# A recurrent kernel on one core: own weight loads ahead of the waits, and spare matmuls between the steps

## The chip, the cores and the metric

The kernel runs on one core of a Trainium2 chip. The metric is the device time of one execution in microseconds (us). Engines are named as in the profile: PE is TensorE's matmul, PEld its weight load, DVE VectorE, ACT ScalarE, POOL GpSimd, SP SyncE.

## What is computed

The input is 4 sequences of 1024 steps with 128 features. All of the reference acts along features or along time, so it can be streamed tile by tile:

```python
x = x + 0.5 * _L0_ffn_ref(_layernorm(x), w_up, w_down)      # "pre": ternary weights, gelu
x = x + _L0_attn_ref(_layernorm(x), Wi, bi, Wh, bh)         # recurrence, below
x = x + 0.5 * _L0_ffn_ref(_layernorm(x), w_up, w_down)      # "post"
x = x + 0.5 * _L1_ffn_ref(_layernorm(x), ...)               # cap = 4 // 16 = 0: a layer norm
x = x + _L1_attn_ref(_layernorm(x), guides)                 # "traj": window of 8 steps
x = x + 0.5 * _L1_ffn_ref(_layernorm(x), ...)               # "last"

def step(h, xt):                                            # the recurrence, 1024 times
    h_new = jnp.tanh(xt + h @ Wh.T + bh)
    return (h_new, h_new)
```

The recurrence is the serial part: each of the 1024 values of h (4 columns of 128 numbers, one for each sequence) needs the one before it.

## The kernel before, in words

**Tiles and slots.** A tile is 32 time steps of the 4 sequences, so 128 columns; there are 32 tiles (`TILES`). Each tile of the recurrence has 32 slots k (`STEPS`), one for each time step. Every engine runs the same nest, tile r by slot k, and in each slot it does its part of one recurrent step and then a piece of other work, the fill. The order is written out by hand: `fill(r, par, k)` of each engine says what is done in slot k. Tile r = -1 is the head (the first tile's pre stage and the preparation of the weights), and after the last tile a tail runs the remaining stages without a recurrence (`after_recurrence`).

**One recurrent step.** h is kept as a float16 guess and a low part. For step k:
- PE, `ahead_step`: waits for `near` (h_near of step k-1, on ACT), then the four-column matmul ZP<-h_near with the weights `wh_low`, then three four-column matmuls Z<-guess with the three bfloat16 parts of Wh (`wh_parts`).
- PE, `low_step`: waits for `hlo` (on DVE), then the four-column matmul Z<-h_lo with `wh_low`, which makes Z complete.
- ACT, `foresee`: guess = tanh(ZP). ACT, `step`: HF = tanh(Z) in float32, then h_near = tanh(Z) in float16.
- DVE, `step`: h_lo = HF - guess.

Every matmul carries its own weight load, which comes right before it and behind its wait.

**The fills on PE.** Slot by slot: the transposes of 128 x 128 float32, 8 `up` matmuls of 128 columns for each of the two feed-forward stages (slots 7 to 9, 11 and 13), 8 `down` matmuls of 128 columns for each (12, 14, 18, 21), 4 `gram` matmuls of 256 columns for each (15, 16, 22, 23), the products with Wi (26, 27), the window and the guides (1, 19, 28). Slots 2, 4, 6, 10, 20, 25 and 29 to 31 have none. In the program fill k-1 stands behind the step of slot k, so what is issued between step k and step k+1 is fill(k-1).

**PSUM.** Z has two banks of 512 float32 columns, Z[0] and Z[1], used by turns of the tile; only columns 0 to 127 of each hold sums.

**Head.** PE first waits for the identity (`in_id`), then sums absolute weights, transposes, and waits for the ternary weights (`tern`) that DVE makes (`ternary_weights`, then `recurrent_weights` for `wh_low` and the parts).

Lines that the steps touch: L852 is the helper `mm` of all plain matmuls, L913 the transpose, L383, L384 and L390 the three tanh of ACT, L470 the subtraction on DVE.

Of the kernel before, what the change touches and what calls it, by code (L numbers as in the profile page):

```python
# [22 lines left out]
P = 128  # L23
# [15 lines left out]
LO = 2048.0  # L39
SHIFT_SLOT = 8  # L40
TAIL_DELAY = 6


def build(nc, x, wup_t, wdown_t, wi_t, wh_t, b_i, b_h, guides, ln_g, ln_b, ident32, ident16, diag_mask,
          window_mats, window_eps, out):
    ctx = ExitStack()
    with ctx:
        def sb(name, shape, dt=fp32):
            return ctx.enter_context(nc.sbuf_tensor(name, shape, dt))

        def bank(name, dt=fp32):
            return ctx.enter_context(nc.psum_tensor(name, [P, 512], dt))
# [6 lines left out]
        up_w = sb("up_w", [P, FF], fp16)  # L59
        down_w = sb("down_w", [P, BLOCKS * D], fp16)  # L60
        wh_parts = sb("wh_parts", [P, 3, P], bf16)
        wh_low = sb("wh_low", [P, P], fp16)
# [3 lines left out]
        ones16 = sb("ones16", [P, P], bf16)  # L66
# [36 lines left out]
        h_lo = [sb(f"h_lo{i}", [P, P], fp16) for i in range(2)]  # L103
        h_near = [sb(f"h_near{i}", [P, P], fp16) for i in range(2)]
# [42 lines left out]
        Z = [bank("Z0"), bank("Z1")]  # L147
        HF = bank("HF")
        U = [bank("U0"), bank("U1")]
        ZP = bank("ZP")  # L150
# [6 lines left out]
        S = {}  # L157
# [15 lines left out]
        z_ready, h_ready, hlo_ready = S["z"], S["h"], S["hlo"]  # L173
        near_ready, zp_ready, guess_ready = S["near"], S["zp"], S["guess"]
# [11 lines left out]
        def stages(r, only=None):  # L186

            if only:
                return tuple(only == s for s in ("pre", "first", "traj", "last"))
            if isinstance(r, int):  # L190
                return (r + 1 < TILES, 0 <= r - 1 < TILES, 0 <= r - 2 < TILES, 0 <= r - 3 < TILES)
            return True, True, True, True

        def after_recurrence():


            placed = [(k, TILES, "first", k) for k in range(STEPS)]
            for k in range(STEPS):
                late = TAIL_DELAY if k > SHIFT_SLOT else 0
                placed.append((k, TILES, "last", k))  # L200
                placed.append((k + late, TILES, "traj", k))
                placed.append((STEPS - 1 + TAIL_DELAY + k, TILES + 1, "last", k))
                placed.append((STEPS - 1 + late + k, TILES + 1, "traj", k))
                placed.append((2 * STEPS - 1 + TAIL_DELAY + k, TILES + 2, "last", k))
            rank = {(TILES, "first"): 0, (TILES, "last"): 1, (TILES, "traj"): 2, (TILES + 1, "last"): 3,
                    (TILES + 1, "traj"): 4, (TILES + 2, "last"): 5}
            return [(r, stage, k) for _, r, stage, k in sorted(placed, key=lambda e: (e[0], rank[e[1], e[2]]))]
# [7 lines left out]
        def _(sp):  # L215
            def moves(r, par, k, only=None):
                _, _, traj, last = stages(r, only)

                n_b, n_c, shifted = r - 1, r - 2, r - 2
                row, col = (r - 3) * P, (r - 3) * D  # L220
                if k == 7 and traj:
                    p = par
                    after(sp, "emb", n_b)
                    sp.sem_inc(S["passed_sp"], 1)
                    after(sp, "diff", shifted)
                    sp.dma_start(emb_before[BATCH:P, :], emb[p][0:P - BATCH, :]).then_inc(S["shift"], 16)
                    if r == 2:
                        sp.dma_start(emb_before[0:BATCH, :], emb[p][0:BATCH, :]).then_inc(S["shift"], 16)
                    else:
                        sp.dma_start(emb_before[0:BATCH, :], emb[1 - p][P - BATCH:P, :]).then_inc(S["shift"], 16)  # L230
                if k == 15 and last:
                    after(sp, "x6", n_c)
                    sp.sem_inc(S["passed_sp"], 1)
                    sp.dma_start(out[bass.ds(row, P), :], X[:, bass.ds(col, D)]).then_inc(S["stored"], 16)
# [615 lines left out]
        def _(pe):  # L850
            def mm(dst, stationary, moving, start, stop):
                return nc.tensor.matmul(dst, stationary, moving, start=start, stop=stop, skip_group_check=True)  # L852

            def before(par, k):

                end = BATCH * k if k else P
                return par if k else 1 - par, slice(end - BATCH, end)

            def input_copy(r, k):

                if r == 0:
                    pe.wait_ge(S["xi16"], 1)
                else:
                    pe.wait_ge(guess_ready, r * STEPS)
                return mm(ZP[:, 0:P], id16[:], xi16[:], True, False)

            def ahead_step(r, par, k):

                cols = slice(BATCH * k, BATCH * k + BATCH)
                side, last = before(par, k)  # L870
                pe.wait_ge(near_ready, r * STEPS + k)
                mm(ZP[:, cols], wh_low[:], h_near[side][:, last], False, True).then_inc(zp_ready, 1)
                for part in (2, 1, 0):
                    mm(Z[par][:, cols], wh_parts[:, part, :], guess[side][:, last], False, False)

            def low_step(r, par, k):

                cols = slice(BATCH * k, BATCH * k + BATCH)
                side, last = before(par, k)
                pe.wait_ge(hlo_ready, r * STEPS + k)  # L880
                mm(Z[par][:, cols], wh_low[:], h_lo[side][:, last], False, True).then_inc(z_ready, 1)

            def up(s, n, i):

# [30 lines left out]
            def biases(par):  # L915
                mm(Z[1 - par][:, 0:P], bias_rows[:], ones16[:], True, False)
# [14 lines left out]
            def fill(r, par, k, only=None):  # L931

                pre, first, traj, last = stages(r, only)
# [14 lines left out]
                    done.then_inc(S["win"], 1)  # L948
                if k == 3 and pre and r > 0:
                    if r == 1:  # L950
                        pe.wait_ge(S["ones16"], 1)
                        pe.wait_ge(S["biased"], 1)
                    biases(par)
                if k == 5 and pre:
# [66 lines left out]
                if r == -1 and k in (4, 5):  # L1021
                    i = k - 4
# [13 lines left out]
                if r == 0 and k == 27:  # L1036
                    pe.wait_ge(S["gprep"], 11)
                    pe.wait_ge(S["xnlo"], 2)
                    nc.tensor.transpose(A[:, 0:GUIDES], gwork[:], id32[0:GUIDES, 0:GUIDES]).then_inc(S["gpe"], 1)

            def turn(r, par, k):
                opening = r == 0 and k == 0
                if opening:
                    pe.wait_ge(S["in_i16"], 16)
                    input_copy(r, k).then_inc(zp_ready, 1)
                elif k == 0 and not (r == -1):
                    input_copy(r, k)
                if r == 1 and k == 0:
                    pe.wait_ge(S["in_c"], 32)
                if not opening and not (r == -1):  # L1050
                    ahead_step(r, par, k)
                    low_step(r, par, k)
                if k:
                    fill(r, par, k - 1)

            pe.wait_ge(S["in_id"], 16)
            for r in range(-1, TILES):
                for k in range(STEPS):
                    turn(r, r % 2, k)
            for r, stage, k in after_recurrence():  # L1060
                fill(r, r % 2, k, stage)
# [64 lines left out]
```

## Time and profile before

| | us |
|---|---|
| median of 3 runs | 719.97 (719.94 to 720.27) |
| the profiled execution's own time | 719.85 |
| its span, first to last instruction | 718.1 |
| PE busy | 557.5 (78%), 7139 matmuls |
| PEld busy | 368.0 (51%) |
| DVE busy | 546.6 (76%) |
| ACT busy | 496.4 (69%) |
| POOL busy | 326.4 (45%) |

The page has a chain of work that ended last: PE holds 54% of the span in it, ACT 27%, DVE 11%. A matmul's busy time is from its start to its modelled end, and matmuls overlap, so the start-to-start distance of equal matmuls tells what each one occupies. DMA plays no part behind the first 20 us.

### The profile page before, as it was taken

How to read it: one execution, taken by the hardware profiler on the slowest of the kernel's cores; microseconds unless marked ns; L12 is line 12 of the kernel's file. 1: busy time of each engine (PE TensorE's matmuls, PEld its weight loads, DVE VectorE, ACT ScalarE, POOL GpSimd, SP SyncE). 2: the span in 40 equal slices, each digit the busy share in tenths (PEclk: the TensorE clock that was granted, in tenths of full speed). 3: DMA queues.
4: the chain of work that ended last, by engine and by line, in shares of the span. 5: the costliest groups of instructions: out<-in, count | busy, mean ns of one | idle time of the engine just before them, and what ended most of it. 6: DMA issues, size and time to landing. Idle time of an engine off the chain costs nothing.

```text
span 718.1 us, 22270 instructions
## 1 busy us (share of the span) xinstructions
PE 557.5 (78%) x7139; PEld 368.0 (51%) x7139; DVE 546.6 (76%) x3208; ACT 496.4 (69%) x3650; POOL 326.4 (45%) x595
## 2 busy tenths in 40 slices
PE   3677888888888888888888888888888888888631
PEld 2455555555555555555555555555555555555410
DVE  5456887777888877777888777788877778887664
ACT  1577777777777777777777777777777777777610
POOL 2243444455444444554444445544454554444342
DMA  6000000000000000000000000000000000000000
GB/s 189 7 2 5 7 5 10 9 10 9 10 5 8 7 10 9 10 9 10 5 6 9 10 10 9 10 9 7 5 10 9 10 9 10 5 8 8 9 9 11
DMA packets 15594, 9.10 MB, mean 13 GB/s; under 512 B 1330, under 2 KB 15348, under 8 KB 15476
## 3 DMA queue, kind: packets, MB, share of 16 engines
q1 hardware_dynamic: 15476, 7.67, 3.8%
q8 instruction: 56, 0.92, 0.5%
q14 instruction: 62, 0.51, 0.2%
HBM read 3.48 MB, written 2.10 MB: 8 GB/s over the span
## 4 chain that ended last, share of the span: by engine, by line
PE 54%; ACT 27%; DVE 11%; issue 5%; POOL 1%; DMA 0%; SPq 0%; POOLq 0%; DVEq 0%
PE ZP L852 13%; PE U L852 12%; PE Z L852 11%; ACT guess L390 8%; PE DN L852 8%; PE TA L913 6%; ACT HF L383 6%; ACT h_near L384 5%; PE TA L852 4%; ACT pre_g_parts L399 2%; DVE v L709 2%; DVE h_lo L470 1%; ACT v_hi L394 1%; ACT xn_hi L394 1%; ACT pre_g L404 1%
## 5 line engine op out<-in xcount | busy, mean ns | idle before, releaser
L390 ACT ACTIVATE guess<-ZP 128x4 f16<-128x4 f32 x1024 | 177.7, 174 | 159.6 <-PE ZP L852 151.7
L852 PE MATMUL ZP<-h_near,wh_low 128*128 128x4 f16 x1023 | 192.6, 188 | 113.5 <-ACT h_near L384 105.8
L852 PEld LDWEIGHTS ZP<-h_near,wh_low 128*128 128x128 f16 x1023 | 107.3, 105 | 289.9 <-ACT h_near L384 248.4
L470 DVE TENSOR_TENSOR h_lo<-HF,guess 128x4 f16<-128x4 f32 x1024 | 162.9, 159 | 105.5 <-ACT HF L383 92.5
L852 PE MATMUL Z<-guess,wh_parts 128*128 128x4 f16 x3069 | 225.9, 167 | 0.0
L852 PE MATMUL Z<-h_lo,wh_low 128*128 128x4 f16 x1023 | 178.4, 174 | 0.1
L852 PEld LDWEIGHTS Z<-guess,wh_parts 128*128 128x128 bf16 x3069 | 176.1, 110 | 0.0
L384 ACT ACTIVATE h_near<-Z 128x4 f16<-128x4 f32 x1024 | 172.8, 169 | 0.0
L383 ACT ACTIVATE HF<-Z 128x4 f32<-128x4 f32 x1024 | 161.8, 158 | 1.4 <-PE Z L852 0.2
L852 PEld LDWEIGHTS Z<-h_lo,wh_low 128*128 128x128 f16 x1023 | 106.1, 104 | 1.3
L311 POOL TENSOR_TENSOR n_r<-n_mv,p_mhalf 128x1 f32<-128x1 f32 x64 | 34.9, 545 | 129.1 <-DVE n_mv L490 129.1
L305 POOL TENSOR_TENSOR pre_g_parts<-pre_g,pre_g_parts 128x256 f16<-128x256 f32 x64 | 43.4, 679 | 27.9 <-ACT pre_g L404 27.9
L305 POOL TENSOR_TENSOR post_g_parts<-post_g,post_g_parts 128x256 f16<-128x256 f32 x64 | 42.9, 671 | 5.3 <-ACT post_g L404 2.7
L311 POOL TENSOR_TENSOR post_rms<-post_ss,p_half 128x1 f32<-128x1 f32 x32 | 17.4, 543 | 52.9 <-DVE post_junk L517 52.9
L852 PE MATMUL DN<-down_w,pre_g_parts 128*128 128x128 f16 x256 | 37.6, 302 | 1.6 <-POOL pre_g_parts L305 1.6
L852 PE MATMUL U<-down_w,post_g_parts 128*128 128x128 f16 x256 | 37.6, 303 | 1.5 <-POOL post_g_parts L305 1.5
L852 PE MATMUL DN<-pre_g_parts 128*128 128x256 f16 x128 | 37.5, 398 | 0.0
L852 PE MATMUL U<-post_g_parts 128*128 128x256 f16 x128 | 37.5, 398 | 0.0
L852 PE MATMUL U<-pre_a_lo,up_w 128*128 128x128 f16 x128 | 36.8, 314 | 0.0
L311 POOL TENSOR_TENSOR e_r<-e_mv,p_mhalf 128x1 f32<-128x1 f32 x32 | 18.5, 578 | 39.9 <-DVE e_mv L484 39.9
L311 POOL TENSOR_TENSOR ln_r<-ln_mv,p_mhalf 128x1 f32<-128x1 f32 x32 | 17.4, 543 | 39.9 <-DVE ln_mv L484 39.9
L852 PE MATMUL U<-pre_a_hi,up_w 128*128 128x128 f16 x128 | 33.8, 291 | 1.7 <-DVE up_w L748 1.7
(194 smaller groups left out, 1395.8 us busy)
## 6 DMA issues: line engine op xcount, KB each, us to landing
result<-X SPq DMA_DIRECT2D x32, 64.0 KB, 1.6
emb_before<-emb SPq DMA_DIRECT2D x32, 62.0 KB
X<-x SPq DMA_DIRECT2D x3, 512.0 KB, 7.2
emb_before<-emb SPq DMA_DIRECT2D x32, 2.0 KB
X<-x SPq DMA_DIRECT2D x1, 448.0 KB, 3.9
w<-w_up_t SPq DMA_DIRECT2D x1, 256.0 KB, 2.7
w<-w_down_t SPq DMA_DIRECT2D x1, 256.0 KB, 3.1
wmats<-window_mats SPq DMA_DIRECT2D x1, 192.0 KB, 4.8
```

The source lines that it names most:

```text
L305: nc.gpsimd.tensor_tensor(f["g_parts"][:, b, 1, :], f["g"][:, half * 256:half * 256 + 256].rearrange("p (b c) -> p b c", b=2), f["g_parts" ...
L311: nc.gpsimd.tensor_tensor(dst, src, exponent, ALU.pow).then_inc(S[made], 1)
L383: nc.scalar.activation(HF[:, cols], Z[par][:, cols], ACT.Tanh).then_inc(h_ready, 1)
L384: nc.scalar.activation(h_near[par][:, cols], Z[par][:, cols], ACT.Tanh).then_inc(near_ready, 1)
L390: nc.scalar.activation(guess[par][:, cols], ZP[:, cols], ACT.Tanh).then_inc(guess_ready, 1)
L394: nc.scalar.activation(dst, src, ACT.Copy, scale=scale).then_inc(S[made], 1)
L399: nc.scalar.activation(F[s]["g_parts"][:, 2 * half:2 * half + 2, 0, :], U[half][:, 0:256].rearrange("p (b c) -> p b c", b=2), ACT.Gelu)
L404: nc.scalar.activation(F[s]["g"][:, half * 256:half * 256 + 256], U[half][:, 0:256], ACT.Gelu).then_inc(S[s + f"g{half}"], 1)
L470: nc.vector.tensor_tensor(h_lo[par][:, cols], HF[:, cols], guess[par][:, cols], ALU.subtract).then_inc(hlo_ready, 1)
L709: nc.vector.scalar_tensor_tensor(v[:, 0:D], A[:, 0:D], c2[:], vn[:], ALU.mult, ALU.add)
L852: return nc.tensor.matmul(dst, stationary, moving, start=start, stop=stop, skip_group_check=True)
L913: nc.tensor.transpose(T, src, id32[:]).then_inc(S[made], 1)
```

## The change

It does four things.

1. A new helper `loaded` issues a matmul without a weight load. In `ahead_step` and in `low_step` the load of `wh_low` is now an instruction of its own that stands ahead of the wait, and the matmul behind the wait has no load.
2. `LOW_SPARE` puts one spare matmul behind the low step of slots 1 to 27: 384 columns in twelve of them, 128 in fifteen. It uses the weights `wh_low` that are in the array and the moving data `up_w`, and writes into columns 128 to 511 of the Z bank of the other tile, which nobody reads.
3. `IDLE` puts a load of `wh_low` and a spare matmul of 256 columns behind the fill in slots 3, 5, 7, 11, 21 and 26.
4. In the head there are 40 matmuls of 128 columns on `ones16` ahead of the wait for the identity, and 14, 14, 28 and 8 more in slots 7, 13, 24 and 26 of tile -1 (`HEAD_SPARE`).

```diff
+IDLE = (3, 5, 7, 11, 21, 26)
+LOW_SPARE = {k: 384 for k in (2, 3, 4, 5, 6, 7, 11, 18, 20, 21, 25, 26)}
+LOW_SPARE.update({k: 128 for k in (1, 8, 9, 10, 12, 13, 14, 15, 16, 17, 19, 22, 23, 24, 27)})
+HEAD_SPARE = {7: 14, 13: 14, 24: 28, 26: 8}
...
+            def loaded(dst, stationary, moving, start, stop):
+
+                return nc.tensor.add_instruction(mybir.InstMatmult(
+                    name=nc.get_next_instruction_name(), start_tensor_calc=start, stop_tensor_calc=stop,
+                    ldweights=False, bass_skip_group_check=True, tile_size=(P, P), tile_position=(0, 0),
+                    engine=nc.tensor.engine, ins=[nc.tensor.lower_ap(moving), nc.tensor.lower_ap(stationary)],
+                    outs=[nc.tensor.lower_ap(dst)]))
...
                 side, last = before(par, k)
+                nc.tensor.ldweights(wh_low[:])
                 pe.wait_ge(near_ready, r * STEPS + k)
-                mm(ZP[:, cols], wh_low[:], h_near[side][:, last], False, True).then_inc(zp_ready, 1)
+                loaded(ZP[:, cols], wh_low[:], h_near[side][:, last], False, True).then_inc(zp_ready, 1)
...
                 side, last = before(par, k)
+                nc.tensor.ldweights(wh_low[:])
                 pe.wait_ge(hlo_ready, r * STEPS + k)
-                mm(Z[par][:, cols], wh_low[:], h_lo[side][:, last], False, True).then_inc(z_ready, 1)
+                loaded(Z[par][:, cols], wh_low[:], h_lo[side][:, last], False, True).then_inc(z_ready, 1)
...
                 if k == 3 and pre and r > 0:
                     if r == 1:
-                        pe.wait_ge(S["ones16"], 1)
                         pe.wait_ge(S["biased"], 1)
...
+            def keep_busy(par, n):
+
+                if n:
+                    loaded(Z[1 - par][:, P:P + n], wh_low[:], up_w[:, 0:n], False, False)
+
+            def spare(count, opens=False):
+                for i in range(count):
+                    mm(Z[1][:, P:2 * P], ones16[:], ones16[:], opens and i == 0, False)
+
             def turn(r, par, k):
                 opening = r == 0 and k == 0
+                if r == -1:
+                    spare(HEAD_SPARE.get(k, 0))
...
                     ahead_step(r, par, k)
                     low_step(r, par, k)
+                    keep_busy(par, LOW_SPARE.get(k, 0))
                 if k:
                     fill(r, par, k - 1)
-
+                if k in IDLE and r >= 0:
+                    nc.tensor.ldweights(wh_low[:])
+                    keep_busy(par, 2 * P)
+
+            pe.wait_ge(S["ones16"], 1)
+            spare(40, True)
             pe.wait_ge(S["in_id"], 16)
```

**PE in the middle of a tile.** Here is a step, a fill of four `up` matmuls and the next step with its four `down` matmuls, before (a matmul of L852 has its load in itself, which is no row):

```order
L852 MATMUL ZP<-h_near,wh_low 128x4 [waits near]
L852 MATMUL Z<-guess,wh_parts 128x4 x3
L852 MATMUL Z<-h_lo,wh_low 128x4 [waits hlo]
L852 MATMUL U<-post_a_hi,up_w 128x128 [waits pre_g1]
L852 MATMUL U<-post_a_lo,up_w 128x128
L852 MATMUL U<-post_a_hi,up_w 128x128
L852 MATMUL U<-post_a_lo,up_w 128x128
L852 MATMUL ZP<-h_near,wh_low 128x4 [waits near]
L852 MATMUL Z<-guess,wh_parts 128x4 x3
L852 MATMUL Z<-h_lo,wh_low 128x4 [waits hlo]
L852 MATMUL DN<-down_w,pre_g_parts 128x128 [waits pre_glo1]
```

and the same place with the change:

```order
L883 LDWEIGHTS wh_low
L860 MATMUL ZP<-h_near,wh_low 128x4 [waits near]
L856 MATMUL Z<-guess,wh_parts 128x4 x3
L893 LDWEIGHTS wh_low
L860 MATMUL Z<-h_lo,wh_low 128x4 [waits hlo]
L860 MATMUL Z<-up_w,wh_low 128x128
L856 MATMUL U<-post_a_hi,up_w 128x128 [waits pre_g1]
L856 MATMUL U<-post_a_lo,up_w 128x128
L856 MATMUL U<-post_a_hi,up_w 128x128
L856 MATMUL U<-post_a_lo,up_w 128x128
L883 LDWEIGHTS wh_low
L860 MATMUL ZP<-h_near,wh_low 128x4 [waits near]
```

The two loads have moved ahead of the waits, and a spare matmul of 128 columns stands between the low step and the fill, so five blocks of 128 columns now lie between two steps where there were four.

**PE at the start of the program.** Before:

```order
L852 MATMUL TA<-absum,ones 128x1 [waits abs,ones,in_id]
L913 MATMUL TA<-id,pre_xs 128x128 [waits pre_xs]
L852 MATMUL HF<-absum,ones 128x1 [waits abs,ones]
L852 MATMUL U<-pre_a_hi,up_w 128x128 [waits pre_a_lo,tern]
L852 MATMUL U<-pre_a_lo,up_w 128x128
```

and with the change:

```order
L856 MATMUL Z<-ones 128x128 [waits ones16]
L856 MATMUL Z<-ones 128x128 x39
L856 MATMUL TA<-absum,ones 128x1 [waits abs,ones,in_id]
L927 MATMUL TA<-id,pre_xs 128x128 [waits pre_xs]
L856 MATMUL HF<-absum,ones 128x1 [waits abs,ones]
L856 MATMUL Z<-ones 128x128 [waits tern]
L856 MATMUL Z<-ones 128x128 x13
L856 MATMUL U<-pre_a_hi,up_w 128x128 [waits pre_a_lo]
```

The first forty stand where PE waited for the identity; the next fourteen stand behind the wait for the ternary weights and ahead of the first `up` matmul, which needs the same weights.

## Rows read from the trace of the kernel before

**Rows 1.** Windows: each engine's busy us (count), then PEclk, DMA share, GB/s.

```profile
100.00:300.00 200.00, 166.33 (x2164) 110.30 (x2165) 160.79 (x963) 149.90 (x1108) 97.66 (x176) 1.00 0.03 9
```

**Rows 2.** Timeline (start us, us, what) of equal matmuls, head and middle.

```profile
8.43 0.31 PE L852 MATMUL U<-pre_a_lo,up_w 128*128 128x128 f16 x1
8.53 0.31 PE L852 MATMUL U<-pre_a_hi,up_w 128*128 128x128 f16 x1
...
296.81 0.31 PE L852 MATMUL U<-post_a_lo,up_w 128*128 128x128 f16 x1
...
296.92 0.31 PE L852 MATMUL U<-post_a_hi,up_w 128*128 128x128 f16 x1
```

**Rows 3.** Timeline of one step of the recurrence without a late wait.

```profile
302.16 0.16 ACT L383 ACTIVATE HF<-Z 128x4 f32<-128x4 f32 x1
...
302.23 0.17 ACT L384 ACTIVATE h_near<-Z 128x4 f16<-128x4 f32 x1
302.35 0.16 DVE L470 TENSOR_TENSOR h_lo<-HF,guess 128x4 f16<-128x4 f32 x1
...
302.45 0.10 PEld L852 LDWEIGHTS ZP<-h_near,wh_low 128*128 128x128 f16 x1
302.45 0.19 PE L852 MATMUL ZP<-h_near,wh_low 128*128 128x4 f16 x1
...
302.50 0.22 PE L852 MATMUL Z<-guess,wh_parts 128*128 128x4 f16 x3
...
302.58 0.17 PE L852 MATMUL Z<-h_lo,wh_low 128*128 128x4 f16 x1
...
302.68 0.17 ACT L390 ACTIVATE guess<-ZP 128x4 f16<-128x4 f32 x1 [0.28 <-PE ZP L852]
302.79 0.16 ACT L383 ACTIVATE HF<-Z 128x4 f32<-128x4 f32 x1
```

**Rows 4.** The chain that ended last (start us, us, what), at a fill of four matmuls.

```profile
302.12 0.45 PE U L852 x4
302.57 0.07 PE ZP L852
```

**Rows 5.** Timeline of a step whose h_lo comes late on DVE.

```profile
298.43 0.14 DVE L470 TENSOR_TENSOR h_lo<-HF,guess 128x4 f16<-128x4 f32 x1
...
298.63 0.19 PE L852 MATMUL Z<-h_lo,wh_low 128*128 128x4 f16 x1
...
298.85 0.16 ACT L383 ACTIVATE HF<-Z 128x4 f32<-128x4 f32 x1
```

**Rows 6.** Groups: line, engine, operation, shapes, count | busy us, mean ns | idle before.

```profile
L852 PE MATMUL Z<-guess,wh_parts 128*128 128x4 f16 x3069 | 225.9, 167 | 0.0
L852 PE MATMUL ZP<-h_near,wh_low 128*128 128x4 f16 x1023 | 192.6, 188 | 113.5 <-ACT h_near L384 105.8
L852 PE MATMUL Z<-h_lo,wh_low 128*128 128x4 f16 x1023 | 178.4, 174 | 0.1
...
L852 PE MATMUL DN<-down_w,pre_g_parts 128*128 128x128 f16 x256 | 37.6, 302 | 1.6 <-POOL pre_g_parts L305 1.6
```

**Rows 7.** Timeline: the first and the last of the 1023 matmuls on h_near.

```profile
19.96 0.19 PE L852 MATMUL ZP<-h_near,wh_low 128*128 128x4 f16 x1 [0.42 <-ACT h_near L384]
...
679.28 0.19 PE L852 MATMUL ZP<-h_near,wh_low 128*128 128x4 f16 x1 [0.33 <-ACT h_near L384]
```

**Rows 8.** Waits from 100 to 600 us: total us, times, longest.

```profile
DVE h_lo L470 <- ACT HF L383: 57.3, 168, 0.5
```

**Rows 9.** The chain that ended last, in the head.

```profile
5.31 0.59 PE TA L852 x2
...
8.35 0.62 PE U L852 x4
...
11.59 1.48 PE DN L852 x8
```

**Rows 10.** Timeline: the memset that makes the ones.

```profile
0.80 0.20 POOL L275 MEMSET ones<- 128x128 bf16 x1
```

## The prediction

> **What bounds the kernel now.** I read the windows first. In the middle of the recurrence [rows 1] every engine is busy for a large share (PE 166 of 200 us, DVE 161, ACT 150) and DMA moves 9 GB/s, so transfers are out. No engine is full by that, and the question is what one step waits for. The recurrence runs from 19.96 to 679.28 us [rows 7]: 659.3 us in 1022 distances between 1023 matmuls, 0.645 each. The head of 20 us and the tail of 39 us lie outside.
>
> The timeline of one undisturbed step [rows 3] shows a period of 0.63 (HF at 302.16, the next at 302.79) and three loops in it, each counted between starts:
> - the near loop: HF to h_near 0.07, h_near to its matmul ZP 0.22, ZP to the low matmul 0.13 (five loads and matmuls in a row), low matmul to the next HF 0.21. Sum 0.63: this one binds.
> - the low loop: HF to h_lo 0.19, h_lo to the low matmul 0.20 at least, low matmul to HF 0.21 to 0.22. I take the second and third distance from a step in which h_lo came late and the matmul really waited for it: 298.43, 298.63, 298.85 [rows 5]. Sum 0.61.
> - the guess loop: h_near to ZP 0.22, ZP to guess 0.23, guess to HF 0.11, HF to h_near 0.07. Sum 0.63, but here HF waits for Z and not for guess, so the 0.11 can shrink.
>
> The remaining 0.015 of the mean is from slots with a long fill on PE or DVE; over 1022 steps it is 15 us.
>
> The chain that ended last is mostly PE because a fill of four matmuls of 128 columns takes 0.45 [rows 4]: PE is then just done when the next h_near arrives. Such a matmul is modelled at 302 ns [rows 6], but what it occupies is the distance of equal ones: 0.10 to 0.11 in the head and in the middle [rows 2]. 128 columns in 0.107 are 1.2 columns per ns: **TensorE runs at its lower level, 1.2 GHz,** even though the granted clock stands at 1.00 in the window [rows 1]. The spacing decides; that column cannot have recorded the level. So a change that only adds matmuls can gain, if it lifts the clock to 2.4 GHz.
>
> **The change, part by part.** The spare matmuls come to 12 x 384 + 15 x 128 + 6 x 256 = 8064 columns a tile, 63 blocks of 128. At 1.2 GHz they take 63 x 0.107 = 6.7 us of PE per tile of 20.6, at 2.4 GHz half of it. I forecast that the dense head lifts the clock and the spares hold it up, since only slots 28 to 31 and 0 are without one. No row shows the upper level, so every price at it is bounded between none and half of the duration at the lower.
>
> *Room for the spares.* A step leaves PE 0.63 - 0.13 - 0.05 = 0.45 for fills. With the change 18 slots hold five blocks (640 columns) and 6 hold more (the largest about 900 columns, slot 2). At 2.4 GHz five blocks take 0.27 and 900 columns 0.38: both fit, the next ZP isn't late, and they cost nothing.
>
> *The load ahead of the wait.* In the undisturbed step [rows 3] the load and the matmul on h_near start together at 302.45, so the load waited with the matmul. The price of it: the matmul on h_near is modelled at 188 ns, the low one at 174 and the parts at 167 [rows 6], so 14 to 21 ns in a loop where it really waits. The Trainium skill (TensorE: Matmul & The Clock Gate, "Back-to-back issue gap" and Part 2) says that the queue pulls a load ahead of matmuls in flight, by which a load of its own would gain nothing here. The load at 302.45 [rows 3] disagrees, for a load behind a wait. From the rows I take 0.02, with ends 0 and 0.03 (the distance between neighbouring matmuls of the step, 0.13 / 4).
>
> *PE inside the loops at 2.4 GHz.* ZP to low matmul, 0.13: between 0.065 and 0.13, I take 0.08. A four-column matmul of 174 ns: between 87 and 174. Since 128 columns instead of 4 add only 302 - 167 = 135 ns of the modelled time, four columns themselves are 4 ns of it, and the rest is a fixed way through the array; I take 20 ns off, nearer to nothing.
> The same page ("Single matmul latency") gives (219 + N)/1.2 against (398 + N)/2.4, for four columns 186 and 168 ns: 18 ns off, an estimate by the skill.
>
> The loops then: near 0.07 + 0.20 + 0.08 + 0.19 = 0.54; low 0.19 + 0.20 + (0.22 - 0.02 - 0.02) = 0.57; guess 0.07 + 0.20 + 0.21 + 0.10 = 0.58, with a floor for guess to HF that no row shows. I take **0.59 for an undisturbed step**, as waits for semaphores of three engines now arrive nearly together; ends 0.56 and 0.62. So 0.04 less than 0.63. What is late next is h_lo on DVE and the guess on ACT.
>
> *Where DVE gives no room.* In 500 us, some 775 steps, DVE waited for HF only 168 times [rows 8], so in most steps it came straight from other work; its busy share is 80% [rows 1]. I put 10 of 32 slots down as full on DVE and give them 0.015, the rest 0.04: 22 x 0.04 + 10 x 0.015 = 1.03 us a tile. The slots in which a transpose and up matmuls made PE late give back about 0.12 a tile. Sum 1.15 x 32 = **36.8 us off**.
>
> *Head.* The forty matmuls take 40 x 0.107 = 4.3 us from 1.00, the end of the memset [rows 10] on, to 5.3, just where PE began anyway [rows 9]: 0 to +0.1. The fourteen ahead of the up matmuls stand behind the wait for the ternary weights and ahead of matmuls that start at 8.35 on the chain: +0.78 at 2.4 GHz (14 x 0.056, half of a spacing and a little), +1.5 at 1.2. The other three groups stand ahead of waits for POOL and DVE, whose work lasts longer than 14, 28 or 8 x 0.056: hidden at 2.4 GHz. Faster: the first four up matmuls, 4 x 0.107 halved, -0.2; the eight down and four gram matmuls, 1.48 in the chain [rows 9], -0.75; the five products with Wi, -0.25. Sum with the 0.78 -0.4, ends -1 and +2.
>
> *Tail.* No spares there, PE is busy for a few us in 39, and the clock may fall: 0, ends -1 and 0.
>
> Against the profiled execution: 719.85 - 36.8 - 0.4 = 682.7; the median of the runs is 0.12 above it, so **683 us**.
>
> **The rivals.**
> - *The clock doesn't stay up* (it never rises behind the head, or falls in the slots with 128 columns). Then the spares displace the steps. Eighteen slots with five blocks need 0.53 where 0.45 is free, +0.09; six with six to eight blocks +0.2: 18 x 0.09 + 6 x 0.2 = 2.8 us a tile, 90 over 32 tiles, less some 10 for the early loads and what is late anyway: **800 us**. For it: before, the steps with full fills ran PE without a gap [rows 4] and the clock stayed at the lower level; and at the upper one the same columns leave PE idle for most of a step. Against it: a low clock makes every slot full, denser than anything in the trace of before, so the state works against itself. The point from which it decides: the forecast gains 37, this loses 80, so the change is slower if the clock is low for more than a third of the recurrence. Chance 0.14.
> - *It alternates,* up in some tiles and down in others: half and half gives (683 + 800)/2 = 740, ends 700 and 780. Chance 0.10.
> - *The load was hidden anyway.* The low loop keeps its 0.02 and the undisturbed step comes to 0.60: 22 x 0.01 x 32 = 7 more and some in the head, **691**. This is what the skill's rule on pulled loads would make. Chance 0.08.
> - *The other engines bind at once:* DVE and ACT hold the full slots at 0.63 and the step gains 0.015 everywhere, so 1022 x 0.015 = 15 us off: **705**. For it the 80% of DVE [rows 1], against it that h_lo was on time in the undisturbed step [rows 3]. Chance 0.08.
>
> The Trainium skill (same page, "Why this matters for your kernels") has only idle gaps between bursts throw the clock back. By that rule this stream, whose gaps before ZP sum to 113.5 us in 1023 steps, 0.11 each, would have been at 2.4 GHz all along and the spares would be mere cost. The early loads alone would be left, 0.015 x 1022 = 15 us off, 705. The spacing of the equal matmuls [rows 2] disagrees, so this case gets no chance.
>
> **How the numbers follow.** The forecast has 0.60: its own range is 658 to 702, from the ends of 0.56 and 0.62 for the undisturbed step with DVE damping the lower one. With the two rivals on its side, 0.76. The range of 660 to 735 holds these and the lower half of the alternating case (0.04), and leaves out the slow case, the other half of the alternating one, and a little below. A measurement here tells 0.2%, 1.4 us, from no change. Faster: 0.76 and a little of the alternating case, 0.77. Within 0.2%: 0.02. Slower: 0.14 and most of the alternating case, 0.21.
>
> **What would show it.** Right: equal matmuls of 128 columns 0.05 to 0.06 apart in the middle; an undisturbed step of 0.58 to 0.60; the load of wh_low before the end of h_near; the low matmul waiting for h_lo; DVE's busy share at 85% and more; the first up matmul of the head at 9.1. Wrong: a spacing of 0.107 in the recurrence, and ZP late behind a spare; or an undisturbed step still at 0.62 with the upper clock, which would mean that the fixed ways between the engines are all there is.

## The result and the profile after

The changed kernel takes 718.65 us (median of 20 runs, 716.96 to 720.78) against 720.16 before (20 runs, 719.83 to 720.80): ratio 0.9983, interval 0.9977 to 0.9989. It is faster by 0.2%, where 683 us had been forecast. The profiled execution took 717.61. Its page, with the totals, the granted clock in 40 slices (tenths of 2.4 GHz) and the groups that answer to [rows 6]:

```profile
span 715.0 us, 23722 instructions
...
PE 617.3 (86%) x8299; PEld 431.6 (60%) x7435; DVE 536.6 (75%) x3208; ACT 488.6 (68%) x3650; POOL 325.1 (45%) x595
...
PEclk9578888888888888888899999899888899998555
...
PE 66%; ACT 13%; DVE 12%; issue 5%; DMA 3%; POOL 1%; SPq 1%; POOLq 0%; DVEq 0%
...
L860 PE MATMUL Z<-up_w,wh_low 128*128 128x128 f16 (+2 forms) x1056 | 289.1, 309 | 0.0
...
L860 PE MATMUL ZP<-h_near,wh_low 128*128 128x4 f16 x1023 | 175.3, 171 | 56.4 <-ACT h_near L388 33.4
...
L860 PE MATMUL Z<-h_lo,wh_low 128*128 128x4 f16 x1023 | 168.1, 164 | 1.5 <-DVE h_lo L474 1.0
```

There are 1056 spare matmuls, and the two matmuls on `wh_low` got shorter by 17 and 10 ns. The idle time before ZP fell from 113.5 to 56.4 us, and PE's share of the chain rose from 54% to 66%: PE stands more in the way than before. The clock isn't steady. Windows of 3 us over one tile (columns as in [rows 1]) show it:

```profile
504.00:507.00 3.00, 2.88 (x45) 1.90 (x39) 2.35 (x14) 2.15 (x18) 1.70 (x4) 1.00 0.02 5
507.00:510.00 3.00, 2.62 (x41) 1.75 (x36) 2.62 (x15) 2.16 (x17) 0.63 (x2) 1.00 0.01 3
510.00:513.00 3.00, 2.19 (x32) 1.64 (x31) 2.81 (x16) 1.94 (x16) 0.96 (x2) 0.52 0.00 0
513.00:516.00 3.00, 3.00 (x36) 2.05 (x30) 2.68 (x21) 1.45 (x13) 1.86 (x3) 0.50 0.01 3
516.00:519.00 3.00, 2.88 (x42) 2.08 (x36) 2.43 (x16) 2.28 (x17) 1.09 (x2) 0.84 0.03 5
```

The clock falls to 1.2 GHz at about 510, in or right behind slots 28 to 31 and 0 of the tile, which have no spares (PE is busy 2.19 of 3 us there), and comes back in slots 7 to 9, after PE has run slots 3 and on without a gap. In one-us windows the same fall stands in nearly every tile, for some 3 to 7 us. The first tile is another matter: the clock was up for parts of the head, but fell at 18.6, before the recurrence began, and stayed at the lower level until 45.9. The windows of that stretch and of the rest:

```profile
19.55:45.90 26.35, 23.96 (x281) 16.05 (x246) 14.38 (x91) 15.53 (x126) 9.39 (x19) 0.50 0.01 2
60.00:100.00 40.00, 36.84 (x501) 25.56 (x448) 30.29 (x183) 29.70 (x225) 18.56 (x33) 0.83 0.03 8
100.00:300.00 200.00, 182.92 (x2491) 128.36 (x2227) 157.84 (x963) 147.78 (x1111) 98.83 (x178) 0.83 0.03 9
300.00:500.00 200.00, 180.20 (x2485) 126.00 (x2223) 158.27 (x968) 147.03 (x1108) 96.20 (x174) 0.88 0.03 9
500.00:680.00 180.00, 159.56 (x2179) 110.59 (x1947) 139.29 (x843) 129.22 (x976) 83.53 (x152) 0.85 0.03 8
```

A mean of 0.85 between the levels 0.5 and 1.0 is the lower level for (1 - 0.85) / 0.5 = 30% of the time; with the first tile it is 32% of the recurrence. The steps at the upper level, from the timeline (answers to [rows 3]):

```profile
335.52 0.16 PE L860 MATMUL Z<-h_lo,wh_low 128*128 128x4 f16 x1
335.55 0.22 PE L860 MATMUL Z<-up_w,wh_low 128*128 128x128 f16 x1
...
335.72 0.16 ACT L387 ACTIVATE HF<-Z 128x4 f32<-128x4 f32 x1
335.79 0.17 ACT L388 ACTIVATE h_near<-Z 128x4 f16<-128x4 f32 x1
...
336.01 0.16 PE L860 MATMUL ZP<-h_near,wh_low 128*128 128x4 f16 x1
...
336.13 0.16 PE L860 MATMUL Z<-h_lo,wh_low 128*128 128x4 f16 x1
...
336.26 0.22 PE L856 MATMUL U<-post_a_lo,up_w 128*128 128x128 f16 x1
336.32 0.22 PE L856 MATMUL U<-post_a_hi,up_w 128*128 128x128 f16 x1
336.33 0.16 ACT L387 ACTIVATE HF<-Z 128x4 f32<-128x4 f32 x1
```

Equal matmuls of 128 columns are now 0.06 apart (336.26, 336.32), so this is 2.4 GHz. But the step is 0.61 us (335.72 to 336.33): HF to h_near 0.07, to ZP 0.22, to the low matmul 0.12, to HF 0.20. Here is the same place at the lower level, in slots 2 and 3 of tile 24:

```profile
513.11 0.16 PE L860 MATMUL ZP<-h_near,wh_low 128*128 128x4 f16 x1
...
513.23 0.16 PE L860 MATMUL Z<-h_lo,wh_low 128*128 128x4 f16 x1
...
513.25 0.48 PE L860 MATMUL Z<-up_w,wh_low 128*128 128x384 f16 x1
...
513.43 0.16 ACT L387 ACTIVATE HF<-Z 128x4 f32<-128x4 f32 x1
513.50 0.17 ACT L388 ACTIVATE h_near<-Z 128x4 f16<-128x4 f32 x1
...
513.52 0.32 PE L856 MATMUL TA<-v_hi,wmats 128*128 128x129 f16 x1
...
513.63 0.32 PE L856 MATMUL TA<-v_lo,wmats 128*128 128x129 f16 x1
...
513.96 0.21 PE L860 MATMUL ZP<-h_near,wh_low 128*128 128x4 f16 x1
```

The spare of 384 columns (513.25) holds the window's four matmuls back until 513.52, 0.11 apart; h_near starts at 513.50 and would be ready at 513.72, but ZP starts at 513.96. This step takes 0.85 us. Yet its ways through the array, 0.12 from ZP to the low matmul and 0.20 to HF, are those of the upper level. That raised the question that the experiments answer: what did the clock give at all?

The median distance of the matmuls ZP in each slot (tiles 4 to 28; slot k is the distance that ends at ZP of step k; in the changed kernel over the distances at the level named) puts a tile side by side:

| us | slots 0-2 | 3-8 | 9, 10 | 11-17 | 18 | 19-31 |
|---|---|---|---|---|---|---|
| before, 1.2 GHz | 1.93 | 3.82 | 1.35 | 4.43 | 0.66 | 8.40 |
| early loads alone (E1), 1.2 GHz | 1.90 | 3.71 | 1.38 | 4.28 | 0.71 | 8.14 |
| changed, level as it came | 1.90 (both) | 4.24 (low) | 1.27 (up) | 4.25 (up) | 0.74 (up) | 8.03 (up) |

Against the kernel with the early loads alone, slots 3 to 8 lose 0.53 us, 17 us over 32 tiles. A typical tile (median of 32 distances together) took 20.59 before, 20.47 with the change, and 20.12 with the early loads alone.

### The profile page after: what moved, and what is told of

Same layout as the page of the kernel before. It is cut to its first block, busy times and chain, and to the rows that moved or that the text cites. A ratio compares the mean times of both kernels' runs of the same rounds, so it can differ in the third digit from the quotient of the medians.

```text
span 715.0 us, 23722 instructions
## 1 busy us (share of the span) xinstructions
PE 617.3 (86%) x8299; PEld 431.6 (60%) x7435; DVE 536.6 (75%) x3208; ACT 488.6 (68%) x3650; POOL 325.1 (45%) x595
## 4 chain that ended last, share of the span: by engine, by line
PE 66%; ACT 13%; DVE 12%; issue 5%; DMA 3%; POOL 1%; SPq 1%; POOLq 0%; DVEq 0%
PE Z L860 26%; PE ZP L860 14%; PE Z L856 9%; PE U L856 6%; PE DN L856 4%; PE TA L856 3%; ACT guess L394 3%; ACT HF L387 3%; PE TA L927 2%; DMA emb_before<-emb 2%; ACT h_near L388 2%; DVE v L713 2%; DVE h_lo L474 1%; ACT v_hi L398 1%; ACT pre_g_parts L403 1%
## 5 line engine op out<-in xcount | busy, mean ns | idle before, releaser
L860 PE MATMUL Z<-up_w,wh_low 128*128 128x128 f16 (+2 forms) x1056 | 289.1, 309 | 0.0
L856 PEld LDWEIGHTS Z<-guess,wh_parts 128*128 128x128 bf16 x3069 | 159.7, 101 | 171.5 <-issue 123.6
L860 PE MATMUL ZP<-h_near,wh_low 128*128 128x4 f16 x1023 | 175.3, 171 | 56.4 <-ACT h_near L388 33.4
L860 PE MATMUL Z<-h_lo,wh_low 128*128 128x4 f16 x1023 | 168.1, 164 | 1.5 <-DVE h_lo L474 1.0
L883 PEld LDWEIGHTS <-wh_low 128*128 128x128 f16 x1023 | 111.8, 109 | 40.0 <-issue 21.3
L893 PEld LDWEIGHTS <-wh_low 128*128 128x128 f16 x1023 | 100.3, 98 | 0.0
L670 DVE RECIPROCAL rec<-omt 64x64 f32<-64x64 f32 x64 | 34.1, 533 | 0.1
L315 POOL TENSOR_TENSOR pre_rms<-pre_ss,p_half 128x1 f32<-128x1 f32 x32 | 17.4, 543 | 30.6 <-DVE pre_junk L521 30.6
L315 POOL TENSOR_TENSOR post_sd<-post_mv,p_half 128x2 f32<-128x2 f32 x32 | 22.5, 704 | 17.3 <-DVE post_mv L488 17.3
L315 POOL TENSOR_TENSOR pre_sd<-pre_mv,p_half 128x2 f32<-128x2 f32 x32 | 22.5, 702 | 14.1 <-DVE pre_mv L488 10.6
L315 POOL TENSOR_TENSOR mag<-mag,p_half 128x1 f32<-128x1 f32 x32 | 17.4, 543 | 24.0 <-ACT sq_junk L430 24.0
```

What stands on the lines that cost most here:

```text
L315: nc.gpsimd.tensor_tensor(dst, src, exponent, ALU.pow).then_inc(S[made], 1)
L670: nc.vector.reciprocal(rec[:, c], omt[:, c]).then_inc(S[f"rec{half}"], 1)
L860: return nc.tensor.add_instruction(mybir.InstMatmult(name=nc.get_next_instruction_name(), start_tensor_calc=start, stop_tensor_calc=stop, ...
L883: nc.tensor.ldweights(wh_low[:])
L893: nc.tensor.ldweights(wh_low[:])
```

## The experiments

The times, with the ratio of each to the kernel before in the same session:

| run | what | us | ratio, interval |
|---|---|---|---|
| E1 | early loads alone | 705.15 | 0.9797 (0.9782 to 0.9811) |
| E2 | the change, and spares in slots 28 to 31 and 0 | 716.61 | 0.9957 (0.9942 to 0.9972) |
| E3 | the spares alone | 731.06 | 1.0151 (1.0134 to 1.0168) |
| E4 | early loads and the head | 704.71 | 0.9792 (0.9778 to 0.9807) |
| E5 | the load ahead of the wait for h_near alone | 719.92 | 0.9997 (0.9988 to 1.0007) |
| E6 | the load ahead of the wait for h_lo alone | 713.80 | 0.9911 (0.9896 to 0.9926) |
| E7 | early loads, 128 columns in slots 1 to 27 | 717.28 | 0.9957 (0.9942 to 0.9972) |
| E8 | as E2 with up to 512 columns | 709.11 | 0.9847 (0.9831 to 0.9864) |
| E9 | as E4, spares only where there is room at 1.2 GHz | 705.50 | 0.9804 (0.9789 to 0.9819) |
| E10 | E8 without tiles 0 and 1 and with less in slots 2, 18, 20 | 713.57 | 0.9911 (0.9890 to 0.9933) |
| E11 | E4 once more | 704.26 | 0.9788 (0.9773 to 0.9803) |

### E1, E3, E4: the parts of the change alone

E1 and E4 take the spares out of the changed kernel:

```diff
-IDLE = (3, 5, 7, 11, 21, 26)
-LOW_SPARE = {k: 384 for k in (2, 3, 4, 5, 6, 7, 11, 18, 20, 21, 25, 26)}
-LOW_SPARE.update({k: 128 for k in (1, 8, 9, 10, 12, 13, 14, 15, 16, 17, 19, 22, 23, 24, 27)})
+IDLE = ()
+LOW_SPARE = {}
```

(E1 also has `HEAD_SPARE = {}` and no `spare(40, True)`.)

> Only the two loads of wh_low ahead of their waits are kept; no spare matmul anywhere. Theory A (the shorter undisturbed step, 0.607 instead of 0.633 us, comes from the early loads and not from the clock, as it stands at 0.609 in slots at the lower level too): undisturbed slots at 0.61, slots with a fill of four matmuls of 128 columns stay near 0.63 because PE is full there at 1.2 GHz, in sum about 10 us off, 708 to 712, clock at 1.2 GHz all along. Theory B (the prediction's: the step shortens by the upper clock, the loads give little): undisturbed slots at 0.62 to 0.63, 716 to 720.

> Early loads and the spare matmuls of the head, none in the recurrence. Both theories: the clock falls in the first tile and stays low, so the time is that of the kernel with early loads alone less the 0.4 us by which the head of the changed kernel is shorter (first matmul on h_near at 19.55 instead of 19.96).

E3 keeps all spares and puts the loads back:

```diff
-                nc.tensor.ldweights(wh_low[:])
                 pe.wait_ge(near_ready, r * STEPS + k)
-                loaded(ZP[:, cols], wh_low[:], h_near[side][:, last], False, True).then_inc(zp_ready, 1)
+                mm(ZP[:, cols], wh_low[:], h_near[side][:, last], False, True).then_inc(zp_ready, 1)
...
-                nc.tensor.ldweights(wh_low[:])
                 pe.wait_ge(hlo_ready, r * STEPS + k)
-                loaded(Z[par][:, cols], wh_low[:], h_lo[side][:, last], False, True).then_inc(z_ready, 1)
+                mm(Z[par][:, cols], wh_low[:], h_lo[side][:, last], False, True).then_inc(z_ready, 1)
```

> All spare matmuls of the change, but the two matmuls on wh_low carry their load behind the wait again. Theory A: undisturbed slots back at 0.63 even with the clock up, so some 0.02 x 900 = 18 us slower than the changed kernel, 732 to 738. Theory B: within 5 us of the changed kernel, 715 to 724.

E1 took 705.15, E4 704.71, E3 731.06. The early loads give 14.6 us by themselves, more than Theory A had put down, and the spares cost: 11.3 us without the loads (E3), 13.5 with them (718.65 against 705.15; 13.1 when each is taken against the kernel before of its own session). E3 lies just under Theory A's 732 to 738, and far from Theory B's range. E1's timeline, with spacing 0.11 of equal matmuls in the same stretch:

```profile
305.02 0.16 ACT L386 ACTIVATE HF<-Z 128x4 f32<-128x4 f32 x1
305.09 0.17 ACT L387 ACTIVATE h_near<-Z 128x4 f16<-128x4 f32 x1
305.21 0.16 DVE L473 TENSOR_TENSOR h_lo<-HF,guess 128x4 f16<-128x4 f32 x1
...
305.31 0.16 PE L859 MATMUL ZP<-h_near,wh_low 128*128 128x4 f16 x1 [0.33 <-ACT h_near L387]
...
305.43 0.17 PE L859 MATMUL Z<-h_lo,wh_low 128*128 128x4 f16 x1
...
305.63 0.16 ACT L386 ACTIVATE HF<-Z 128x4 f32<-128x4 f32 x1
...
307.08 0.31 PE L855 MATMUL U<-pre_a_hi,up_w 128*128 128x128 f16 x1
...
307.19 0.31 PE L855 MATMUL U<-pre_a_lo,up_w 128*128 128x128 f16 x1
```

HF to HF is 0.61 (305.02 to 305.63), with the same 0.12 and 0.20 as at 2.4 GHz. **In the changed kernel the whole gain of the undisturbed step comes from the loads; the upper clock adds nothing to it.** Where the loads stand behind the waits the clock does give a little: in E3 the distances of slots 0 and 1 have a median of 0.634 us at the lower level and 0.625 to 0.626 at the upper. Slots with four blocks of fill, which I had expected to stay at 0.63, came to 0.61 as well: their PE had that much room.

### E5, E6: the two loads apart

E5 is E1 with the second of the two edits of E3, E6 is E1 with the first.

> Of the change only the load ahead of the wait for h_near (the matmul ZP). In the trace of the kernel with both early loads the way from ZP to the low matmul is 0.014 us shorter than before and the way from the low matmul to HF 0.009. If the near loop is the one that binds, both add up: this one alone gives an undisturbed step of about 0.619 us and some 9 us off, 709 to 712. If the low loop bound (rival), this load alone gives nothing, 718 to 720.

> Of the change only the load ahead of the wait for h_lo. Near loop binding: undisturbed step about 0.624 us, some 6 us off, 712 to 715. Low loop binding: this load alone gives all of the 14.6 us, 705.

Alone, the first gives nothing (719.92) and the second 6.3 us (713.80); together 14.6. Each theory has one run for it: E5 came out as if the low loop bound, E6 as if the near loop did. So the two loops were level at 0.63, and the low matmul, whose load E6 moves, is in both of them. E5's timeline:

```profile
309.89 0.16 ACT L386 ACTIVATE HF<-Z 128x4 f32<-128x4 f32 x1
...
310.08 0.17 DVE L473 TENSOR_TENSOR h_lo<-HF,guess 128x4 f16<-128x4 f32 x1
310.18 0.16 PE L859 MATMUL ZP<-h_near,wh_low 128*128 128x4 f16 x1
...
310.30 0.10 PEld L855 LDWEIGHTS Z<-h_lo,wh_low 128*128 128x128 f16 x1
310.30 0.19 PE L855 MATMUL Z<-h_lo,wh_low 128*128 128x4 f16 x1
...
310.52 0.16 ACT L386 ACTIVATE HF<-Z 128x4 f32<-128x4 f32 x1
```

ZP is early, but the low loop holds: 0.19 + 0.22 + 0.22 = 0.63, with the load started behind the wait for h_lo at 310.30. The mean distances over tiles 4 to 28 say the same in ns. In the step that ends in slot 11 the near loop is, in the order HF to h_near, to ZP, to the low matmul, to HF: before 70 + 223 + 130 + 210 = 633; E5 70 + 221 + 120 + 222 = 633, where the 222 includes the load; E6 70, 225, 129 and 202, together 627 unrounded; E1 70 + 220 + 116 + 201 = 607.

### E2, E8: spares in the slots that had none

E2 adds to the changed kernel, E8 the same with 512 columns in slots 0, 30 and 31:

```diff
+QUIET = {k: 384 for k in (0, 28, 29, 30, 31)}
...
                     keep_busy(par, LOW_SPARE.get(k, 0))
+                    if k in QUIET:
+                        loaded(U[1][:, 0:QUIET[k]], wh_low[:], up_w[:, 0:QUIET[k]], False, False)
```

> The changed kernel with one more spare matmul of 384 columns, into U[1], in each of the slots 28 to 31 and 0, which had none. If the clock falls because of these five slots, it is now at the upper level through the whole recurrence, slots 2 to 9 lose their 0.39 us a tile over the kernel before and come to 0.61 to 0.66 each: 16 to 22 us off, 697 to 703. If the fall has another cause, the clock still falls once a tile and the time stays within 3 us of the changed kernel, 716 to 722. The prediction's 683 would need an undisturbed step of 0.59; Theory A says that it stays at 0.607.

> As the changed kernel with spares in slots 28 to 31 and 0 too, now of 512 columns in 30, 31 and 0. In the run with 384 columns a tile at the upper level throughout took 19.97 us, one with early loads alone 20.12, and the tiles with a fall 20.3 to 21.0. If denser spares hold the clock everywhere: 32 x 0.15 = 5 us less than early loads alone, 700 to 703. If the clock still falls in places where no spare was missing: 712 to 718, and the mean granted clock below 0.95.

E2 took 716.61 and its clock still fell, mean 0.853, now in changing slots; but some tiles ran at the upper level throughout, in 19.97 us. E8 took 709.11, mean 0.915. In its windows the clock is nearly held from 47 us on:

```profile
20.00:47.00 27.00, 25.28 (x286) 16.11 (x244) 14.52 (x91) 15.67 (x128) 9.40 (x19) 0.51 0.01 2
47.00:100.00 53.00, 49.22 (x686) 33.11 (x600) 36.29 (x220) 40.24 (x300) 22.89 (x40) 0.96 0.02 6
100.00:300.00 200.00, 187.60 (x2600) 124.13 (x2281) 160.74 (x986) 152.47 (x1134) 99.66 (x180) 0.98 0.03 9
```

So the missing spares were a cause of the falls, but not of all; the 709.11 lies between the two ranges that I gave for E8, 700 to 703 and 712 to 718.

The trace of E8 shows what came before some of the falls that are left, nine from tile 2 to tile 30. Four of them (211.8, 334.7, 457.6 and 577.0, in tiles 9, 15, 21 and 27) come within a step of 1.09 to 1.25 us, or up to 2.3 us behind it, in which DVE waited 0.64 to 0.80 for a transfer of shifted rows. For tile 15, the wait and the windows around it:

```profile
332.38 0.29 DVE L628 TENSOR_TENSOR diff<-emb,emb_before 128x128 f32<-128x128 f32 x1 [0.80 <-DMA emb_before<-emb]
...
331.00:334.00 3.00, 2.37 (x40) 1.73 (x36) 1.09 (x7) 2.37 (x18) 1.57 (x4) 1.00 0.05 14
335.00:338.00 3.00, 3.00 (x32) 1.94 (x28) 1.57 (x11) 1.98 (x15) 1.58 (x3) 0.50 0.02 5
```

Two more (65.0 and 553.1) come within 2 us behind a step of 0.80 or 0.85. The other three have no late step ahead of them. No run took the transfer's wait away, so that it causes these falls is likely and not shown.

An undisturbed tile took 19.96 there against 20.12 of E1. A clock that never falls is worth 0.16 x 32 = 5 us over the early loads; E8 had it in most tiles and lost more than it got in the first 30 steps (20.49 us against 19.18), run at the lower level, and in the disturbed tiles.

### E7, E9, E10: smaller spares

> Both early loads, and one spare matmul of 128 columns in each of the slots 1 to 27, no larger ones and none in the head. If spares at the lower level cost where the fill already holds four blocks (twelve slots, 0.61 to 0.63 us with early loads alone, 0.65 to 0.66 at the lower level in the changed kernel) and nothing elsewhere, and the clock stays low: 0.5 us a tile, 718 to 724. If it goes up for part of the time the cost shrinks, to 708 to 716.

> Both early loads and the head of the change, with spares only where PE has room for them at 1.2 GHz: the columns between two steps (fill and spare) never come to more than 384 where there was no fill, and to some 384 to 512 where there was a small one; slots with four blocks get none. Theory (the spares cost where they take a slot over its room of four blocks at the lower level, and only there): within 1 us of early loads with the head, 704 to 706, if the clock stays low, and 700 to 705 if it rises for a part. Rival (every spare costs, by its place in PE's queue ahead of the next h_near, or by contention): each of the 15 slots would lose a part of its 0.32 us, so 708 and more.

> As the run with the denser spares in slots 28 to 31 and 0, but no spares in tiles 0 and 1, none in slot 2 and 128 instead of 384 columns in slots 18 and 20. In that run the first 30 steps took 20.49 us against 19.18 with early loads alone. If the lower activity of three slots does not let the clock fall: 1.3 us less than 709.1 from the start and a little from the slots, 705 to 708. If it does fall once a tile: 712 to 720. The theory leaves no more than 0.15 us a tile, 5 us in all, to be won over early loads alone by a clock that never falls, so 700 is the floor.

E7 is E1's kernel with

```diff
-LOW_SPARE = {}
+LOW_SPARE = {k: 128 for k in range(1, 28)}
```

E9 is the changed kernel with `IDLE = ()`, the two `QUIET` lines of E2 behind the low step, and

```diff
+LOW_SPARE = {k: 384 for k in (3, 5, 7, 11, 21, 26)}
+LOW_SPARE.update({1: 128, 4: 256, 6: 128, 10: 128, 25: 128})
+QUIET = {0: 384, 28: 256, 30: 384, 31: 384}
```

E10 is E8 with

```diff
+LOW_SPARE.update({2: 0, 18: 128, 20: 128})
...
-                    keep_busy(par, LOW_SPARE.get(k, 0))
+                    keep_busy(par, LOW_SPARE.get(k, 0) if r > 1 else 0)
-                    if k in QUIET:
+                    if k in QUIET and r > 1:
...
-                if k in IDLE and r >= 0:
+                if k in IDLE and r > 1:
```

E11 is E4's kernel.

> The kernel with the early loads and the head of the change once more, to stand beside these two on the same chip: 704 to 706.

E7 took 717.28 at a mean clock of 0.60: low for most of the time, and one more block in slots that held four costs there (the distances of slots 14 to 17 have medians of 0.67 at the lower level, with the loads alone 0.64, 0.60, 0.61 and 0.61). Its time lies between the two ranges expected, 708 to 716 and 718 to 724. E9 took 705.50, beside 704.26 of the same kernel without spares in its session (E11), so fifteen spares a tile cost 1.2 us in all. Its clock was at the lower level through the whole recurrence, with PE busy by the page for all but 0.3 of 200 us:

```profile
100.00:300.00 200.00, 199.71 (x2362) 135.78 (x2213) 161.79 (x981) 151.32 (x1130) 99.34 (x180) 0.50 0.03 9
```

That is a little over what I expected of spares within the room, and far under the rival's 708. E10 took 713.57 at 0.826: with less in slots 2, 18 and 20 the clock fell again, mostly in slots 2 to 5 and 20 to 23, which outweighs the shorter start without spares in tiles 0 and 1.

**E4 and E11, the early loads and the head, are the fastest: 704.3 to 704.7 us, 2.1% under the kernel before.** E1 is 0.4 above E4 in the same session, but their runs overlap (704.72 to 705.18 against 704.41 to 705.11), so that the head gains anything isn't shown.

## Why the prediction was wrong

- *TensorE runs at 1.2 GHz before.* Right. In E9, where the head's spares leave a record of the clock, the column shows 0.50 and the time is that of E1, in which it shows 1.00.
- *Room for the spares.* Right at the upper level: slots 12 to 17 stand at 0.61 with five blocks. Behind slot 2 with its 900 columns the distance is 0.61 in E8 at the upper level, as in E1; at the lower level it is the 0.85 shown above.
- *"The dense head lifts the clock and the spares hold it up."* This step failed. The head lifted the clock, but it fell again before the recurrence and came back only at 45.9; after that it fell once a tile, and the slots behind the fall were the ones with the largest spares. In all it was low for 32% of the recurrence. The rival that alternates named it, at half and half and 740. The prediction's own prices would have put such a kernel at no gain, and it did stand there, but by two errors that cancel: a tile all at the upper level gains 0.63 us (20.59 to 19.96, E8) and not 1.15, so 20 us and not 37; and the time at the lower level cost 17 us ((20.47 - 19.96) x 31, and 1.0 in the first 30 steps) and not 0.32 x (37 + 80) = 37.
- *"0.59 for an undisturbed step", with 0.13 down to 0.08 between ZP and the low matmul and 20 ns off the matmul's way by the clock.* This step failed too, and it weighs as much: 0.52 us a tile, 17 us. The undisturbed step is 0.607, and E1 has it at 1.2 GHz; ZP to the low matmul is 0.116 there and in slots at the upper level. What the clock changes is the 0.107 of a block, 0.06 at 2.4 GHz, and in this kernel that helps a few slots only (9 and 10: 1.38 in E1, 1.27 in the changed kernel). The Trainium skill's estimate (TensorE: Matmul & The Clock Gate, "Single matmul latency"), 18 ns less at the upper level for four columns, isn't seen: low matmul to HF is 0.201 us in E1 and 0.201 in slots at the upper level.
- *The load ahead of the wait, 0.02 at most 0.03.* The size was right for the pair (0.633 to 0.607), its place in the sum was not: I took 0.02 off the way from h_near to ZP, which lost only 3 ns (223 to 220), and gave what else the near loop lost to the clock. The loads gave that too: 14 ns from ZP to the low matmul (130 to 116) and 9 from there to HF (210 to 201). By the runs the loads are worth 14.6 us, more than the whole net gain. The Trainium skill's rule that the queue pulls loads ahead of matmuls in flight (same page, Part 2) would have had them at nothing; the 14.6 us of E1 disagree for loads that stand behind a wait.
- *The low loop at 0.61.* It was 0.63, level with the near loop (E5), so the 0.20 from a late h_lo [rows 5] was some 0.02 too short for a step in which the load starts behind the wait.
- *Head -0.4.* The first matmul on h_near starts at 19.55 instead of 19.96 [rows 7]. That is as forecast, but partly by luck: the fourteen ahead of the up matmuls ran at 1.2 GHz and put the first of these to 9.37, later than the 9.1 of the prediction, and the head isn't the same in every execution. In the eight traces with this head, the first matmul on h_near starts at 19.35 to 19.55 in four (the changed kernel, E3, E4, E9), where the clock rose first before 6 us, and at 20.22 to 20.44 in the other four (E2, E8, E10, E11), where it rose first behind 13; in the five without it at 19.67 to 20.07. *Tail 0:* 38.8 us in both.
- *Slower, 800:* the case of a clock that is low throughout with all spares was not run; E7, low for most of the time with fewer columns, stands at 717. The prices behind the 800 were too high: five blocks at the lower level cost +0.06 (E7, 0.67 against 0.61) and not +0.09, and the six slots 3 to 8 together +0.53.

Sum by what was measured, against the profiled execution of before: early loads -14.6 (E1 against its session); the first 30 steps, 20.16 instead of E1's 19.18, +1.0; in the 31 tiles behind them slots 3 to 8 at the lower level 0.53 x 31 = +16.4, and the other slots against E1, by the table 1.27 - 1.38, 4.25 - 4.28, 0.74 - 0.71 and 8.03 - 8.14, so -0.22 a tile, -6.8; the head -0.5 (19.55 against E1's 20.07). Together -4.5, where the profiled execution took 2.2 less (717.61 against 719.85). The other 2.3 are in what medians of slots leave out, such as tile 15 with 21.60. What makes the clock fall in E2, and in the three tiles of E8 without a late step, stays open.

## What to carry to other kernels

Before paying for a faster engine clock, ask which part of the binding loop scales with it: here the short matmuls between semaphores, once their loads were off the path, did not, only long blocks did. If a loop passes from engine to engine, take the weight load off the path by issuing it ahead of the wait, for every wait of the loop, since loops can be level and one load alone may show nothing. Filler work was nearly free only up to the room that exists at the slow level (1.2 us in E9); beyond it, it makes exactly the stretch slow in which the clock has fallen.

## What the runs showed that I hadn't expected

- The granted clock column shows 1.00 in an execution in which it never changes (before, E1, E5, E6), although equal matmuls are 0.107 apart; one early change, as by the head in E9, and it shows 0.50. There the spacing has to tell the level.
- A PE that is busy for 199.7 of 200 us by the page (E9) didn't lift the clock. The changed kernel, busy for less (182.9 of 200 us), had it up for most of the time.
- The changed kernel spreads over 3.8 us in 20 runs, the one before over 1.0: the mean granted clock of the whole execution lies between 0.789 and 0.826 in them.
- With a shorter step a transfer shows that was nearly hidden, though not quite: in tile 15 DVE waited 0.75 us for the shifted rows (0.41 before, so transfers weren't wholly out there), and the step took 1.20 us (0.83 before):

```profile
336.62 0.16 PE L860 MATMUL ZP<-h_near,wh_low 128*128 128x4 f16 x1
...
336.82 0.29 DVE L627 TENSOR_TENSOR diff<-emb,emb_before 128x128 f32<-128x128 f32 x1 [0.75 <-DMA emb_before<-emb]
337.03 0.15 DVE L474 TENSOR_TENSOR h_lo<-HF,guess 128x4 f16<-128x4 f32 x1
```
